# First linear attention of a four-layer decoder: the feature add moves from VectorE to GpSimd

## The chip, the cores and the metric

One core of one Trainium2 chip runs the whole kernel. The metric is the device time of one execution in microseconds (us); lower is better. The engines are called PE (TensorE), DVE (VectorE), ACT (ScalarE), POOL (GpSimd) and SP (SyncE, which issues most DMAs).

## The reference, cut to what matters

The reference is a decoder of four layers over 32 sequences of 128 tokens, 128 wide. Each layer is a self-attention, a cross-attention and a feed-forward part, each followed by a residual sum and a layer norm. The change touches only the first of these twelve parts, a causal linear attention with 16 heads of 8 elements. Its feature map is elu(x) + 1, taken of query and key. For each head the kernel forms the outer product of key features and values at every token, sums it over the tokens so far, multiplies it with the query features and divides by the same sum made with the keys alone:

```python
q, k = elu(x @ Wq.T) + 1, elu(x @ Wk.T) + 1
num[t] = q[t] @ sum_{s <= t} outer(k[s], v[s])
den[t] = q[t] . sum_{s <= t} k[s] + 1e-8
out = (num / den) @ Wo.T
x = layernorm(x + out)
```

The names above are shortened; the kernel computes elu(x) + 1 as exp(-relu(-x)) + relu(x), which is the sum of two parts that the change is about.

## The kernel before, in words

The kernel works on 8 sequences at a time, in two groups of four, and needs four turns for the 32 sequences. A turn is written out in full, layer after layer, and the four turns follow one another in one program; each engine has its own instruction stream, and semaphores order them.

In the first linear attention an item j (0 to 7) is one sequence, a 128 x 128 tile of tokens by features. Five steps make one item:

- **Projection** (PE, `project`, L286): queries, keys and values into one PSUM bank. It waits until ACT has read the item before.
- **The parts of the features** (ACT, `elu_parts`, L345 to L349): relu(-x) and relu(x) of queries and keys, a copy of the values, then the exponential in place; semaphore `a_elu`. The parts are in `a_ex` and `a_re`, two buffers each.
- **Features** (DVE, `features`, L368): one add of the two parts, 128 x 256, into `a_f`, three buffers; semaphore `a_feat`. `features(0)` and `features(1)` stand ahead of the loop, and `features(j + 2)` ahead of `heads(j)`.
- **Outer product** (POOL, L412): keys by values, 128 x 1024, both operands read with broadcast patterns; semaphore `a_outer`. It waits for `a_feat` and for an older `a_cum`, as it writes over a buffer that PE read.
- **Sum over tokens** (PE, `cumulate`, L293 and L295): a product with a triangular matrix, into two pairs of PSUM banks in turn; semaphore `a_cum`. It waits for the outer product and for `a_mul` of two items earlier.
- **Heads** (DVE, `heads`): L377 and L378 multiply PSUM sums with the queries (`a_mul` when L378 is done), L381 and L382 add up within heads, L384 adds 1e-8 to 16 numbers a row, L386 takes reciprocals, and L388 multiplies numerator and reciprocal, both in SBUF. Drains stand between dependent steps.

Behind item 6 DVE also sums and takes the moments of group 0, and POOL has two short instructions for each reciprocal standard deviation (`pool_rstd`, L239 and L241). The order within each engine is written out by hand.

Of the kernel before, what the change touches and what calls it, by code (L numbers as in the profile page):

```python
# [18 lines left out]
ALU = mybir.AluOpType  # L19
# [50 lines left out]
def build(nc, dram, cols, out, steps):  # L70

    ctx = ExitStack()
    with ctx:
# [6 lines left out]
        def signal(name, events, each=None):  # L80
            s = ctx.enter_context(nc.semaphore(name))
            sems.append(s)
            return Signal(s, events, each=each)
# [85 lines left out]
        def bcast(a, n):  # L169

            return a.rearrange("p (m o) -> p m o", o=1).to_broadcast([a.shape[0], a.shape[1], n])
# [36 lines left out]
        def dve_normalise(dve, key, g, out):  # L208
            dve.wait_ge(rstd_ready.sem, rstd_ready[key, g])
            for b in range(NB):  # L210
                i = nc.vector.tensor_scalar(out[:, b, :], y_tok[g][:, b, :], mean_var[g][:, b, 0:1],
                                            rstd[g][:, b:b + 1], ALU.subtract, ALU.mult)
            i.then_inc(x_ready.sem, 1)

        def dve_sum(dve, key, g, residual=None, twice=False):

            dve.wait_ge(sub_ready.sem, sub_ready[key, g])
            res = x_tok[g] if residual is None else residual
            if key in ("x2", "x3", L1X, L2A, L2X, L3A):
                rk = {"x2": "x1", "x3": "x2"}.get(key, key)  # L220
                dve.wait_ge(res_ready.sem, res_ready[rk, g])
            yf = y_tok[g][:, :, :].rearrange("p b d -> p (b d)")
            rf = res[:, :, :].rearrange("p b d -> p (b d)")
            if twice:
                i = nc.vector.scalar_tensor_tensor(out=yf, in0=rf, scalar=2.0, in1=bank(6 + g),
                                                   op0=ALU.mult, op1=ALU.add)
            else:
                i = nc.vector.tensor_tensor(yf, bank(6 + g), rf, ALU.add)  # L228
            i.then_inc(sub_read.sem, 1)
            dve_moments(dve, key, g)  # L230
# [6 lines left out]
        def pool_rstd(pool, key, g):  # L237
            pool.wait_ge(y_ready.sem, y_ready[key, g])
            nc.gpsimd.tensor_scalar(rstd_e[g][:, :], mean_var[g][:, :, 1], EPS, None, ALU.add)  # L239
            nc.gpsimd.drain()  # L240
            nc.gpsimd.tensor_tensor(rstd[g][:, :], rstd_e[g][:, :], minus_half[:, :], ALU.pow)\  # L241
                .then_inc(rstd_ready.sem, 1)
# [13 lines left out]
        a_ex = [c.take(2 * P) for _ in range(2)]  # L256
        a_re = [c.take(2 * P) for _ in range(2)]
        a_v = [c.take(P) for _ in range(2)]
        a_f = [c.take(2 * P) for _ in range(3)]
# [8 lines left out]
        SEQ = range(NG * NB)  # L268
        a_proj = signal("a_projected", SEQ)
        a_elu = signal("a_elu_parts", SEQ)  # L270
        a_feat = signal("a_features", SEQ)
        a_outer = signal("a_keys_values", SEQ)
        a_cum = signal("a_summed_over_tokens", SEQ)
        a_mul = signal("a_times_query", SEQ)
# [85 lines left out]
            act_copy_state(act, L0A, 0, xT[0][:, :])  # L360

        def dve_l0a(dve):
            def features(j):

                dve.wait_ge(a_elu.sem, a_elu[j])
                if j >= 3:
                    dve.wait_ge(a_cum.sem, a_cum[j - 3])
                nc.vector.tensor_tensor(a_f[j % 3], a_ex[j % 2], a_re[j % 2], ALU.add).then_inc(a_feat.sem, 1)  # L368

            def heads(j):  # L370
                g, b = divmod(j, NB)
                u = j % 2
                q = a_f[j % 3][:, 0:P]
                dve.wait_ge(a_cum.sem, a_cum[j])
                kv = ps[:, 2 + 2 * u:4 + 2 * u, :].rearrange("p k (h e d) -> p (k h) e d", e=8, d=8)
                qb = q.rearrange("p (h o d) -> p h o d", o=1, d=8).to_broadcast([P, 16, 8, 8])
                nc.vector.tensor_tensor(a_kq[u], ps[:, u, 0:P], q, ALU.mult)  # L377
                nc.vector.tensor_tensor(a_pr[u].rearrange("p (h e d) -> p h e d", e=8, d=8), kv, qb, ALU.mult)\  # L378
                    .then_inc(a_mul.sem, 1)
                nc.vector.drain()  # L380
                nc.vector.tensor_reduce(a_den[u], a_kq[u].rearrange("p (h d) -> p h d", d=8), AX.X, ALU.add)  # L381
                nc.vector.tensor_reduce(a_num[u], a_pr[u].rearrange("p (n d) -> p n d", d=8), AX.X, ALU.add)  # L382
                nc.vector.drain()
                nc.vector.tensor_scalar(a_den[u], a_den[u], 1e-8, None, ALU.add)  # L384
                nc.vector.drain()
                nc.vector.reciprocal(a_den[u], a_den[u])  # L386
                nc.vector.drain()
                nc.vector.tensor_tensor(a_o[g][:, b, :].rearrange("p (h e) -> p h e", e=8),  # L388
                                        a_num[u].rearrange("p (h e) -> p h e", e=8), bcast(a_den[u], 8), ALU.mult)\
                    .then_inc(a_on.sem, 1)  # L390

            features(0)
            features(1)
            for j in SEQ:
                if j + 2 in SEQ:
                    features(j + 2)
                heads(j)
                if j == 6:
                    dve_sum(dve, L0A, 0, x_in[0])
            if Signal.turn:  # L400
                dve.wait_ge(stored.sem, stored.past())
            dve_normalise(dve, L0A, 0, x_tok[0])
            dve_sum(dve, L0A, 1, x_in[1])

        def pool_l0a(pool):
            for j in SEQ:
                pool.wait_ge(a_feat.sem, a_feat[j])
                if j >= 2:
                    pool.wait_ge(a_cum.sem, a_cum[j - 2])
                k = a_f[j % 3][:, P:2 * P].rearrange("p (h o d) -> p h o d", o=1, d=8).to_broadcast([P, 16, 8, 8])  # L410
                v = a_v[j % 2].rearrange("p (h e o) -> p h e o", e=8, o=1).to_broadcast([P, 16, 8, 8])
                nc.gpsimd.tensor_tensor(a_kv[j % 2].rearrange("p (h e d) -> p h e d", e=8, d=8), k, v, ALU.mult)\  # L412
                    .then_inc(a_outer.sem, 1)
                if j == 7:
                    pool_rstd(pool, L0A, 0)
            pool_rstd(pool, L0A, 1)
# [2963 lines left out]
```

## Time and profile before

| | us |
|---|---|
| runs of the kernel before | 4571.74, 4585.07, 4599.38 |
| median | 4585.07 |
| the profiled execution, its own time | 4570.63 |
| the profiled execution, span from the first to the last instruction | 4569.0 |
| one feature add on DVE (L368) | 0.42 |
| one outer product on POOL (L412) | 1.95 |

The profile is of one execution. An engine's busy time is what its instructions took; an idle time is put down to what ended it. The timeline gives the start of a row, its length, the engine, the line of the kernel, the operation, what is written and read, and the shape. The chain is followed back from the last instruction, at each step to what released it.

### The profile page before, as it was taken

Reading aid. Unit: us, or ns where it says so; the run is one execution under the profiler, and the core shown is the slowest. Engines: PE = TensorE matmul, PEld = TensorE weight load, DVE = VectorE, ACT = ScalarE, POOL = GpSimd, SP = SyncE. Lnnn points to the kernel's source line nnn. Section 1 sums busy time; section 2 is a strip of 40 time slices with the busy share of each in tenths; the row PEclk is TensorE's granted clock in tenths of the full one; section 3 lists DMA queues with packets and bytes.
Section 4 is the critical chain, followed back from the end, with each engine's and each line's share of the span. In section 5 each row is a group of like instructions: output and inputs, shape, how many; then the busy total and the mean of one; then the engine's idle time right before and its main releaser. Section 6 shows DMA issues by size and latency. Waiting matters only on the chain.

```text
span 4569.0 us, 70898 instructions
## 1 busy us (share of the span) xinstructions
PE 4069.8 (89%) x26355; PEld 2374.7 (52%) x26355; DVE 2519.5 (55%) x5854; ACT 1858.5 (41%) x3464; POOL 1106.8 (24%) x1253
## 2 busy tenths in 40 slices
PE   6899989989789998988978998898897899899899
PEld 3445458743444545874344454586434445468543
DVE  5657353754665635375475563536547666354654
ACT  2334222637333423263733342336463244223545
POOL 2112022324211202232321120223332122122332
PEclk9999999999999999999998999999999999999999
DMA  3000015000100001500010000140001000024000
GB/s 109 1 4 27 8 57 169 1 20 1 63 1 4 27 8 60 166 1 20 0 64 1 4 27 8 68 158 1 20 0 64 1 4 31 29 73 128 20 1 5
DMA packets 77911, 165.72 MB, mean 36 GB/s; under 512 B 10252, under 2 KB 54028, under 8 KB 74788
## 3 DMA queue, kind: packets, MB, share of 16 engines
q1 hardware_dynamic: 57604, 144.92, 9.2%
q0 software_dynamic: 4096, 8.40, 0.6%
q10 hardware_dynamic: 15872, 7.87, 0.6%
q8 instruction: 214, 3.51, 0.3%
q14 instruction: 125, 1.02, 0.1%
HBM read 145.04 MB, written 16.12 MB: 35 GB/s over the span
## 4 chain that ended last, share of the span: by engine, by line
PE 43%; issue 33%; DVE 8%; POOL 6%; ACT 4%; POOLq 2%; DVEq 2%; DMA 0%; SPq 0%; ACTq 0%
PE ps L2794 7%; PE ps L2202 4%; PE ps L802 3%; PE ps L2493 2%; PE ps L2229 2%; POOL rstd L241 2%; PE ps L815 2%; PE ps L2743 2%; PE ps L1059 2%; PE ps L1094 1%; PE ps L1086 1%; DVE arena L1391 1%; PE ps L2787 1%; PE ps L1071 1%; PE ps L1040 1%
## 5 line engine op out<-in xcount | busy, mean ns | idle before, releaser
L239 POOL TENSOR_SCALAR rstd_e<-mean_var 128x4 f32<-128x4 f32 x120 | 27.3, 228 | 1509.7 <-DVE mean_var L205 1509.3
L1710 ACT ACTIVATE arena<-ps 77x512 f32<-77x512 f32 x384 | 196.1, 590 | 393.5 <-PE ps L1617 393.5
L188 PE MATMUL ps<-ones_bf 128*128 128x512 bf16 x1331 | 331.8, 388 | 6.5 <-DVE arena L378 3.5
L2794 PE MATMUL ps<-w_even,w_odd 128*128 128x512 f32 x640 | 305.1, 621 | 2.8 <-issue 2.8
L802 PE MATMUL ps<-xT,w_even 128*128 128x512 f32 (+1 forms) x544 | 269.3, 618 | 0.4
L2202 PE MATMUL ps<-arena,w_even 128*128 128x128 f32 x1920 | 234.7, 275 | 4.5 <-issue 3.4
L2202 PEld LDWEIGHTS ps<-arena,w_even 128*128 128x128 f32 x1920 | 223.9, 192 | 5.5 <-issue 4.5
L1903 PE MATMUL ps<-arena,w_odd 128*128 128x512 f32 x512 | 220.4, 592 | 0.0
L188 PEld LDWEIGHTS ps<-ones_bf 128*128 128x128 bf16 x1331 | 120.9, 99 | 189.6 <-issue 65.9
L886 ACT ACTIVATE arena<-ps,w_even 128x512 f32<-128x512 f32 (+1 forms) x136 | 93.4, 687 | 309.2 <-PE ps L802 309.2
L196 ACT ACTIVATE xT<-ps 128x512 f32<-128x512 f32 x96 | 57.2, 599 | 387.1 <-PE ps L182 387.1
L228 DVE TENSOR_TENSOR y_tok<-ps,x_tok 128x512 f32<-128x512 f32 x64 | 43.9, 687 | 308.9 <-PE ps L740 254.0
L2290 ACT ACTIVATE arena<-ps 128x512 f32<-128x512 f32 x152 | 90.7, 597 | 276.9 <-PE ps L2202 203.2
L1229 POOL TENSOR_TENSOR arena<-arena 128x1024 f32<-128x1024 f32 x64 | 121.4, 1897 | 326.4 <-DVE arena L1198 326.4
L2794 PEld LDWEIGHTS ps<-w_even,w_odd 128*128 128x128 f32 x640 | 119.4, 196 | 153.3 <-issue 148.5
L2351 DVE TENSOR_TENSOR arena<-ps,arena 128x512 f32<-128x512 f32 x120 | 82.9, 690 | 206.5 <-ACT arena L2290 206.0
L945 DVE SCALAR_TENSOR_TENSOR arena<-ps,w_even,arena 128x512 f32<-128x512 f32 (+1 forms) x136 | 101.5, 746 | 159.2 <-ACT arena L886 159.2
L1406 POOL TENSOR_TENSOR arena<-arena 128x1024 f32<-128x1024 f32 x64 | 121.6, 1902 | 277.4 <-DVE arena L1401 277.4
L3083 POOL TENSOR_TENSOR w_even<-w_even,arena 128x512 f32<-128x512 f32 x128 | 143.9, 1151 | 185.1 <-DVE arena L3053 101.5
L1579 PE MATMUL ps<-arena 32*128 32x308 f32 x768 | 149.0, 464 | 24.0 <-DVE arena L1757 13.7
L815 PE MATMUL ps<-arena,w_even 128*128 128x512 f32 (+1 forms) x272 | 146.4, 621 | 19.0 <-DVE arena L951 16.6
L802 PEld LDWEIGHTS ps<-xT,w_even 128*128 128x128 f32 (+1 forms) x544 | 102.9, 194 | 113.9 <-issue 109.2
(467 smaller groups left out, 9284.3 us busy)
## 6 DMA issues: line engine op xcount, KB each, us to landing
w_even<-in_w8x SPq DMA_DIRECT2D x120, 512.0 KB, 3.8
w_even<-in_w SPq DMA_DIRECT2D x4, 3313.5 KB, 11.0
w_odd<-in_w SPq DMA_DIRECT2D x4, 2824.5 KB, 9.9
w_even<-in_w SPq DMA_DIRECT2D x4, 2820.0 KB, 9.7
w_odd<-in_w SPq DMA_DIRECT2D x4, 2095.0 KB, 8.6
w_odd<-in_w SPq DMA_DIRECT2D x4, 2048.0 KB, 15.3
w_even<-sorted_rows SPq DMA_DIRECT2D x24, 256.0 KB, 3.7
expert_rows<-arena ACTq DMA_DIRECT2D x24, 256.0 KB
```

Source lines behind the costliest of these rows:

```text
L188: nc.tensor.matmul(bank(k), ones_bf[:, :], ones_bf[:, :].rearrange("p (r k) -> p r k", r=1) .to_broadcast([P, 4, P]), start=True, stop=True)
L802: mm = nc.tensor.matmul(ps[0:rows, k + i % 2, :], lhsT, xT[g][:, :], start=True, stop=True)
L815: nc.tensor.matmul(bank(6 + g), lhsT, f_hw[i % 2][0:rows, :], start=(p == 0), stop=False)\
L945: i1 = nc.vector.scalar_tensor_tensor(out=dst[0:rows, :], in0=ps[0:rows, 2 + i % 2, :], scalar=bu, in1=f_sg[i % 2][0:rows, :], op0=ALU.add ...
L1229: nc.gpsimd.tensor_tensor(b_P[i % 3], b_P[i % 3], bcast(b_sum[i % 3], P), ALU.mult).then_inc(b_nm.sem, 1)
L1406: nc.gpsimd.tensor_tensor(m["P"][u % 3], m["P"][u % 3], bcast(m["sum"][u % 3], m["nk"]), ALU.mult)\
L1579: mm = nc.tensor.matmul(ps[:, i, 0:4 * KC], m["q"][g][r:r + 32, b * P:(b + 1) * P], m["kx"][g][r:r + 32, b, :, :], start=True, stop=(L != ...
L1710: nc.scalar.activation(m["PT"][j % 2][:, c, :], bank(2 + c)[0:KC, :], ACT.Exp, scale=scale)\
L1903: mm = nc.tensor.matmul(bank(4 + n % 2), W(L1F, w)[:, k * T + c * P:k * T + (c + 1) * P], src[g][:, k, :], start=(k == 0), stop=(k == 3))
L2202: mm = nc.tensor.matmul(ps[:, 2 * k + i % 2, c * P:(c + 1) * P], e_wx[m][:, k * T + c * P:k * T + (c + 1) * P], x, start=True, stop=True)
L2794: nc.tensor.matmul(o, W(L3F, "ew2")[:, p * 384 + m * P:p * 384 + (m + 1) * P], i_hm[g][4 * (j - 1) + p], start=(p == 0), stop=False)
L3083: nc.gpsimd.tensor_tensor(i_hm[g][4 * k + p], i_h[g][p], i_mb[g][4 * k + p], ALU.mult)\
```

## The change

The feature add leaves DVE and goes to POOL, directly in front of the outer product of the same item. POOL now waits for `a_elu` itself, and, as the add writes over an `a_f` buffer that `heads` of three items earlier read queries from, for `a_mul` of that item. A drain stands between the add and the outer product. The eight adds of a turn, thirty-two in all, keep their shape and operands. No DMA is touched.

```diff
         def dve_l0a(dve):
-            def features(j):
-                dve.wait_ge(a_elu.sem, a_elu[j])
-                if j >= 3:
-                    dve.wait_ge(a_cum.sem, a_cum[j - 3])
-                nc.vector.tensor_tensor(a_f[j % 3], a_ex[j % 2], a_re[j % 2], ALU.add).then_inc(a_feat.sem, 1)
...
-            features(0)
-            features(1)
             for j in SEQ:
-                if j + 2 in SEQ:
-                    features(j + 2)
                 heads(j)
...
         def pool_l0a(pool):
             for j in SEQ:
-                pool.wait_ge(a_feat.sem, a_feat[j])
+                pool.wait_ge(a_elu.sem, a_elu[j])
+                if j >= 3:
+                    pool.wait_ge(a_mul.sem, a_mul[j - 3])
+                nc.gpsimd.tensor_tensor(a_f[j % 3], a_ex[j % 2], a_re[j % 2], ALU.add).then_inc(a_feat.sem, 1)
+                nc.gpsimd.drain()
                 if j >= 2:
                     pool.wait_ge(a_cum.sem, a_cum[j - 2])
```

## Rows read from the trace of the kernel before

**Rows 1.** The page: busy time by engine, and the chain's shares by engine.
```profile
PE 4069.8 (89%) x26355; PEld 2374.7 (52%) x26355; DVE 2519.5 (55%) x5854; ACT 1858.5 (41%) x3464; POOL 1106.8 (24%) x1253
...
PE 43%; issue 33%; DVE 8%; POOL 6%; ACT 4%; POOLq 2%; DVEq 2%; DMA 0%; SPq 0%; ACTq 0%
```
**Rows 2.** The chain in order of time, first turn: start, length, what.
```profile
34.57 0.29 DVE arena L377
...
55.71 1.95 POOL arena L412
```
**Rows 3.** The timeline, DVE, one item (the second) of the first turn.
```profile
38.37 0.42 DVE L368 TENSOR_TENSOR arena<-arena 128x256 f32<-128x256 f32 x1
38.70 0.28 DVE L377 TENSOR_TENSOR arena<-ps,arena 128x128 f32<-128x128 f32 x1
38.90 1.22 DVE L378 TENSOR_TENSOR arena<-ps,arena 128x1024 f32<-128x1024 f32 x1
...
40.41 1.21 DVE L382 TENSOR_REDUCE arena<-arena 128x128 f32<-128x1024 f32 x1
41.70 0.17 DVE L384 TENSOR_SCALAR arena<-arena 128x16 f32<-128x16 f32 x1
41.95 0.25 DVE L386 RECIPROCAL arena<-arena 128x16 f32<-128x16 f32 x1
42.27 0.29 DVE L388 TENSOR_TENSOR arena<-arena 128x128 f32<-128x128 f32 x1
...
42.82 0.28 DVE L377 TENSOR_TENSOR arena<-ps,arena 128x128 f32<-128x128 f32 x1
```
**Rows 4.** The timeline, DVE, starts of items 5 and 6.
```profile
55.55 0.28 DVE L377 TENSOR_TENSOR arena<-ps,arena 128x128 f32<-128x128 f32 x1
...
59.33 0.28 DVE L377 TENSOR_TENSOR arena<-ps,arena 128x128 f32<-128x128 f32 x1
```
**Rows 5.** The timeline, POOL, the outer product of item 3.
```profile
38.87 1.95 POOL L412 TENSOR_TENSOR arena<-arena 128x1024 f32<-128x1024 f32 x1 [2.24 <-DVE arena L368]
```
**Rows 6.** The timeline, POOL and DVE at once, in two later stretches.
```profile
106.45 1.27 POOL L704 TENSOR_TENSOR arena<-y_tok,w 128x512 f32<-128x512 f32 x1 [3.74 <-PE ps L182]
...
107.86 1.26 POOL L706 TENSOR_TENSOR arena<-arena,w 128x512 f32<-128x512 f32 x1
...
108.35 1.06 DVE L652 TENSOR_TENSOR arena<-arena 128x256 f32<-128x256 f32 x1
...
414.15 2.04 POOL L1518 TENSOR_TENSOR w_even<-arena,const 128x512 f32<-128x512 f32 x2
...
415.29 0.92 DVE L1556 CAST arena<-arena 128x16 bf16<-128x16 f32 x1
```
**Rows 7.** Single lines of DVE: count, length in ns (min/median/max), first and last start.
```profile
L652 DVE TENSOR_TENSOR arena<-arena x64: 424/426/1072, 78.2 to 3549.3; 128x256 f32<-128x256 f32 x64
...
L2041 DVE TENSOR_SCALAR arena<-arena x8: 426/427/1553, 565.1 to 3971.5; 128x512 f32<-128x512 f32 x8
...
L382 DVE TENSOR_REDUCE arena<-arena x32: 1207/1209/1220, 36.3 to 3476.2; 128x128 f32<-128x1024 f32 x32
```
**Rows 8.** Single lines of POOL, the same columns.
```profile
L1554 POOL TENSOR_TENSOR arena<-arena x64: 218/221/316, 592.0 to 4382.4; 128x16 f32<-128x16 f32 x64
...
L1518 POOL TENSOR_TENSOR w_even<-arena,const x64: 1037/1039/1079, 414.1 to 4376.4; 128x512 f32<-128x512 f32 x64
...
L3091 POOL TENSOR_TENSOR arena<-arena x32: 1259/1267/1272, 1050.6 to 4549.1; 128x512 f32<-128x512 f32 x32
```
**Rows 9.** The timeline, start of the first turn.
```profile
28.62 0.42 ACT L349 ACTIVATE arena<-arena 128x256 f32<-128x256 f32 x1
...
32.11 0.51 PEld L293 LDWEIGHTS ps<-arena,const 128*128 128x128 f32 x2
...
36.11 0.42 ACT L349 ACTIVATE arena<-arena 128x256 f32<-128x256 f32 x1
...
37.58 0.17 DVE L384 TENSOR_SCALAR arena<-arena 128x16 f32<-128x16 f32 x1
```

## The prediction, made before the changed kernel ran

> **What bounds the kernel now.** I read the page first. PE is busy 89% of the span, DVE 55%, POOL 24%, and the chain that ended last is mostly PE's [rows 1]. That average says nothing of the one stage that is changed, so I went to the chain in order of time: from 34.57 us the first linear attention of the first turn is DVE's alone, step after step, until POOL's last outer product at 55.71 [rows 2]. The timeline shows why. One item of `heads` with one feature add takes DVE from 38.70 to 42.82, that is 4.12 us, without a gap longer than a drain [rows 3]; POOL needs 1.95 us for the outer product of an item and had stood idle for 2.24 us waiting for DVE's feature add [rows 5]. So DVE sets the pace here, POOL has 2.2 us an item to spare, and POOL's product starts at 38.87 only because the add stands behind the item before. I then looked for what happens elsewhere in this trace when the two engines work at once, since the change makes them do so at other moments.
>
> **What is removed.** The last items of a turn have no add ahead of them, and one of them takes 59.33 - 55.55 = 3.78 us [rows 4]. The add thus costs DVE 4.12 - 3.78 = 0.34 us an item, less than its 0.42 us because it overlaps the next multiplication [rows 3]. Of the eight adds of a turn the first three run while DVE waits for the first sum from PE, so their removal is worth nothing. Five are on the path: 5 x 0.34 = 1.70 us a turn, 6.8 us in four turns. That is the whole gain.
>
> **What is added on POOL.** One add of 128 x 256, one drain, two waits. The trace has no such add on POOL. From below: 0.22 us for 16 columns; from above: 1.27 us for 512 columns [rows 8]. Between 16 and 512 columns the rows rise by (1.04 - 0.22)/496 = 1.65 ns to (1.27 - 0.22)/496 = 2.1 ns a column, so 240 more columns make 0.62 to 0.73 us; I take 0.67 and call it an estimate. The drain costs 0.14 us: L704 ends at 107.72 and L706, behind a drain, starts at 107.86 [rows 6]. POOL's work on an item becomes 0.67 + 0.14 + 1.95 = 2.76 us, under 3.78, so POOL does not become the bound by its busy time, and with 1.27 us it would be 3.36, still under.
>
> **What starts when.** Let S be the start of L377 of item j. L378 ends at S + 1.42, L384 starts at S + 3.00, L388 at S + 3.57, and the next item could start at S + 3.78 [rows 3, 4]. The new add of item j + 3 waits for `a_mul` of item j, that is for S + 1.42. DVE's end reaches POOL 0.08 us later (38.37 + 0.42 = 38.79, then 38.87) [rows 3, 5]. So the add runs from S + 1.50 to S + 2.17 and the outer product from S + 2.31 to S + 4.26. Before, the product started just behind the add, 0.17 us into an item, and was over at 40.82, 0.88 us ahead of L384 [rows 3, 5]: it never met L384 or L388. Now it lies over both. Queued behind the new wait on POOL are this product and all later ones; ACT waits for a product of two items earlier and PE's sum for the product itself, but POOL is two items ahead of DVE, so neither keeps DVE waiting.
>
> **Whether the two can run at once.** Here the trace decides. L652 is a DVE product of two SBUF operands and takes 0.43 us; started 0.49 us into POOL's L706 it took 1.06 us [rows 6, 7]. POOL's row ends at 109.12, and 109.41 - 0.43 = 108.98: DVE began to work 0.14 us ahead of the recorded end of POOL. A cast of only 16 columns did the same behind the second L1518 (0.92 us at 415.29), and L2041, an add of a constant with one SBUF operand, went from 0.43 to 1.55 us [rows 6, 7]. A reduction doesn't suffer: L382 overlaps the end of POOL's product by 0.4 us (40.41 against 40.82) and stays within 1.21 to 1.22 us in all 32 [rows 3, 5, 7]. So I expect L388, with two operands in SBUF, to wait for POOL, and L384 as well, which is like L2041 but 16 columns wide; no row shows L384 itself meeting POOL.
>
> The Trainium skill (SBUF — State Buffer, Who interferes with whom) says the same as a rule: a GpSimd instruction and a VectorE instruction with two SBUF inputs, or a copy, cast or `tensor_scalar` in a two-port mode, exclude each other, and the second one waits out the first in full. By that rule L384 waits and the sum is the one below; by the rows on 16 columns alone, of which none is a `tensor_scalar`, it might not, and the sum would be the second rival's. The trace agrees with the rule but for 0.14 us, by which DVE starts ahead of the end of POOL's row.
>
> **The sum.** For an item whose product lies over L384: L384 starts at S + 4.26 - 0.14 = S + 4.12 in place of S + 3.00, which is 1.12 us late, and L386, L388 and the next item follow at their old distances, with POOL already done. The item takes 3.78 + 1.12 = 4.90 us. POOL then waits for the next `a_mul`, so the pattern repeats. It holds for items 1 to 4 (adds of items 4 to 7): 4 x 1.12 = 4.48 us. Items 5 to 7 have no POOL work behind them.
>
> Item 0 needs the start of the turn. ACT's first exponential ends at 29.04 [rows 9], so POOL's first add runs 29.12 to 29.79 and its product 29.93 to 31.88; PE loads for the first sum at 32.11 [rows 9], so item 0 of `heads` is not late. POOL goes on without a pause: product 1 to 34.60, product 2 to 37.32, and add 3 (its exponential ends at 36.53 [rows 9]) from 37.28 to 37.95. L384 is due at 37.58 [rows 9], inside that add: it starts at 37.81, L388 is due at 38.39, and by then product 3 (38.09 to 40.04) holds DVE off: L388 starts at 39.90 in place of 38.14 (34.57 + 3.57), and the item is about 1.75 us late. If DVE wins that race, by 0.3 us, item 0 loses only 0.1 us and item 1 some 1.6, and the turn is 1.2 us better. In all a turn loses 1.75 + 4.48 = 6.23 us and gains 1.70: +4.5 us, four turns +18.1 us. With an add of 0.22 us, worked through in the same way, the turn loses 4.1 (+10 us in all), with 1.27 us it loses 8.9 (+29 us). Behind item 7 everything in the turn waits for DVE's result, so nothing takes the delay back. The profiled execution's own time is 4570.6 us, which makes 4588.7; it lies 14.4 us under the median of the runs, 4585.07, and against that median I forecast 4603 us, 0.4% more.
>
> The Trainium skill (GPSIMD Engine Reference, Engine selection) puts a two-input elementwise operation on GpSimd at about twice VectorE's time; by that the add would be 0.84 us, an estimate from its figure, and the sum about +21 us.
>
> **The rivals.**
> 1. *The engines don't disturb each other here* (the other side). Then L384 and L388 keep their places, and only the 1.70 us a turn remain: -6.8 us, 4578. For it: L382 runs unharmed beside POOL, and L384 moves 16 columns. Against it: L652, doubled by a POOL row just like these [rows 6, 7]. It decides if POOL's product ends, or lets go, before S + 3.00, that is 1.1 us earlier than worked out.
> 2. *Only L388 is held, L384 is not.* L388 is due at S + 3.57 and can start at S + 4.12: 0.55 us for each of four items, 2.2, and 0 to 1.7 for item 0, as it comes within 0.1 us of product 3. Less 1.70 that is +0.5 to +2.2 us a turn, +2 to +9 us: 4587 to 4594. For it: no row of a 16-column constant add under POOL. Against it: L2041 and the cast.
> 3. *POOL's add costs as much as its dearest rows.* At 1.27 us the sum is +29 us, 4614. For it: the steep start of such rows (0.22 us for 16 columns, 1.27 for 512) [rows 8]. Against it: half the columns.
>
> **How the numbers follow.** The forecast, +13 to +23 us, gets 0.60; rival 1 gets 0.12, rival 2 0.15, rival 3 0.13. The range must reach from rival 1 to rival 3, and a little beyond as the runs of before themselves differ by 27.7 us: 4574 to 4626. The forecast's own range is 4598 to 4608. A difference of 0.5% (22.9 us) is about what a measurement can tell from no change, and my forecast lies just under it. Slower by more: rival 3, and a share of the forecast whose upper end and measured spread cross the line, 0.30 together. Faster by more: none of the cases reaches it, only the spread of the runs, 0.05. Within 0.5%: 0.65.
>
> **What would show it.** In the changed profile: DVE's L368 gone; POOL's add at 0.62 to 0.73 us; L384 lengthened from 0.17 to some 1.3 us in items 1 to 4 of each turn, ending 0.03 us behind the product; starts of L377 4.9 us apart there and 3.78 in the items behind; L388 long in item 0. I am wrong if L384 stays at 0.17 us (rival 1 or 2, told apart by L388), if POOL waits for anything but `a_mul` from item 3 on, or if the time lost in this stage, about 4.5 us a turn, is not what the span has gained.

## The result and the profile after

The changed kernel took 4618.87 us (median of 6 runs, 4613.38 to 4622.73) against 4583.31 us before: ratio 1.0076, 95% interval 1.0053 to 1.0100. Run again on two other occasions, 7 runs each, it took 4608.95 (1.0059, 1.0038 to 1.0080) and 4611.42 us (1.0040, 1.0019 to 1.0062). The mean of the 20 runs is 4612.5 us, 25 us above the mean of 84 further runs of the kernel before, taken on those occasions and with the experiments (4587.2); the first six lie at the upper end. The change thus makes the kernel slower by about 0.55%. Seven lines left the file above the heads, so L370 to L381 of the changed kernel are L377 to L388 of before; its add on POOL is L399 and its outer product L405.

The page, with the two lines that answer to [rows 1], shows little: DVE lost 32 instructions and yet is busy for 15 us more, and PE, with the same number of products, for 51 us more.

```profile
PE 4120.5 (89%) x26355; PEld 2400.8 (52%) x26355; DVE 2534.3 (55%) x5822; ACT 1858.1 (40%) x3464; POOL 1131.1 (24%) x1285
...
PE 45%; issue 32%; DVE 8%; POOL 6%; ACT 4%; POOLq 2%; DVEq 2%; DMA 0%; ACTq 0%
```

The timeline shows DVE's side. First come lines of item 0 in the first turn and all but L374 of item 2, which answers to [rows 3]; then the starts of items 5 and 6, which answer to [rows 4]; then items 0 and 1 in the second turn.

```profile
38.06 0.46 DVE L377 TENSOR_SCALAR arena<-arena 128x16 f32<-128x16 f32 x1
...
38.91 1.83 DVE L381 TENSOR_TENSOR arena<-arena 128x128 f32<-128x128 f32 x1
...
45.69 0.28 DVE L370 TENSOR_TENSOR arena<-ps,arena 128x128 f32<-128x128 f32 x1
45.89 1.21 DVE L371 TENSOR_TENSOR arena<-ps,arena 128x1024 f32<-128x1024 f32 x1
...
47.40 1.21 DVE L375 TENSOR_REDUCE arena<-arena 128x128 f32<-128x1024 f32 x1
48.68 1.43 DVE L377 TENSOR_SCALAR arena<-arena 128x16 f32<-128x16 f32 x1
50.18 0.25 DVE L379 RECIPROCAL arena<-arena 128x16 f32<-128x16 f32 x1
50.51 0.29 DVE L381 TENSOR_TENSOR arena<-arena 128x128 f32<-128x128 f32 x1
50.72 0.28 DVE L370 TENSOR_TENSOR arena<-ps,arena 128x128 f32<-128x128 f32 x1
...
60.78 0.28 DVE L370 TENSOR_TENSOR arena<-ps,arena 128x128 f32<-128x128 f32 x1
...
64.56 0.28 DVE L370 TENSOR_TENSOR arena<-ps,arena 128x128 f32<-128x128 f32 x1
...
1182.52 0.29 DVE L370 TENSOR_TENSOR arena<-ps,arena 128x128 f32<-128x128 f32 x1 [6.97 <-PE ps L295]
...
1186.49 0.28 DVE L370 TENSOR_TENSOR arena<-ps,arena 128x128 f32<-128x128 f32 x1
...
1189.48 1.87 DVE L377 TENSOR_SCALAR arena<-arena 128x16 f32<-128x16 f32 x1
...
1191.96 0.28 DVE L370 TENSOR_TENSOR arena<-ps,arena 128x128 f32<-128x128 f32 x1
```

And POOL's side of the same moments:

```profile
37.76 0.73 POOL L399 TENSOR_TENSOR arena<-arena 128x256 f32<-128x256 f32 x1
38.64 1.95 POOL L405 TENSOR_TENSOR arena<-arena 128x1024 f32<-128x1024 f32 x1 [0.16 <-issue]
...
47.25 0.73 POOL L399 TENSOR_TENSOR arena<-arena 128x256 f32<-128x256 f32 x1 [2.20 <-DVE arena L371]
48.13 1.95 POOL L405 TENSOR_TENSOR arena<-arena 128x1024 f32<-128x1024 f32 x1 [0.16 <-issue]
...
1185.70 0.72 POOL L399 TENSOR_TENSOR arena<-arena 128x256 f32<-128x256 f32 x1
```

In item 2 the add starts when L371, the big product, has ended, and the outer product covers 48.13 to 50.08. The add of 1e-8 to 16 columns, due at 48.68, is recorded with 1.43 us in place of 0.17 and ends at 50.11. All that follows moves with it: the item takes 50.72 - 45.69 = 5.03 us, where it took 4.12 [rows 3]. Without POOL's work behind it an item takes 64.56 - 60.78 = 3.78 us, as before [rows 4]. L375, the reduction, runs beside the same two POOL rows and keeps its 1.21 us.

How long the whole stage takes is read from stretches between ACT's first L345 of a turn and DVE's second residual sum (L228), for each of the four turns. The columns are the stretch, its length, busy time (and count) of PE, PEld, DVE, ACT and POOL, the granted clock (1 is 2.4 GHz, and it is either that or half of it, so 0.90 means a fifth of the stretch at 1.2 GHz), and DMA. Before:

```profile
27.72:72.76 45.04, 34.48 (x122) 17.27 (x120) 33.62 (x78) 11.76 (x35) 16.85 (x10) 0.97 0.02 7
1163.68:1209.83 46.15, 33.76 (x122) 17.14 (x120) 34.50 (x81) 13.04 (x36) 16.85 (x10) 0.97 0.10 26
2302.69:2348.50 45.81, 34.15 (x122) 17.40 (x120) 34.73 (x81) 13.04 (x36) 16.93 (x11) 0.95 0.09 26
3436.25:3481.60 45.35, 33.09 (x122) 16.46 (x120) 34.61 (x82) 13.04 (x36) 16.85 (x10) 0.98 0.10 26
sum 182.35, PE 135.48 PEld 68.26 DVE 137.47 ACT 50.88 POOL 67.48; mean PE 33.87 PEld 17.07 DVE 34.37 ACT 12.72 POOL 16.87
```

After:

```profile
27.76:78.12 50.36, 38.42 (x122) 19.56 (x120) 37.46 (x69) 11.75 (x35) 22.57 (x18) 0.90 0.02 6
1174.67:1224.75 50.08, 37.55 (x122) 18.50 (x120) 37.16 (x74) 13.03 (x36) 22.47 (x18) 0.90 0.09 24
2318.18:2367.92 49.74, 37.56 (x122) 18.21 (x120) 37.17 (x73) 13.04 (x36) 22.48 (x18) 0.90 0.09 24
3458.26:3508.00 49.74, 37.56 (x122) 18.24 (x120) 37.40 (x73) 13.04 (x36) 22.49 (x19) 0.90 0.09 24
sum 199.92, PE 151.09 PEld 74.52 DVE 149.18 ACT 50.86 POOL 90.02; mean PE 37.77 PEld 18.63 DVE 37.30 ACT 12.71 POOL 22.50
```

The stage lost 199.92 - 182.35 = 17.6 us, against 18.1 forecast; in two more profiled executions of the changed kernel it took 198.1 and 199.4 us. The two profiled spans differ by 48.0 us (4617.0 against 4569.0), so 30 us of this pair lie outside the stage, where not one instruction was changed. The sums over the four stretches behind the stages, before and then after, show what grew there:

```profile
sum 4358.93, PE 3930.67 PEld 2304.08 DVE 2379.68 ACT 1805.17 POOL 1037.45; mean PE 982.67 PEld 576.02 DVE 594.92 ACT 451.29 POOL 259.36
...
sum 4389.32, PE 3965.79 PEld 2323.95 DVE 2382.79 ACT 1804.76 POOL 1039.21; mean PE 991.45 PEld 580.99 DVE 595.70 ACT 451.19 POOL 259.80
```

PE is busy for 35 us more with the same number of products, DVE, ACT and POOL for 3 us more at most. The granted clock, averaged over the span, was 0.953 against 0.965. The runs of the kernel before show what that is worth: of its 84 runs the ten with a clock of 0.964 or more took 4573.5 us in the mean and the nine with 0.956 or less 4602.4 us, the same kernel each time. The profiled execution of before, at 0.965, was like the former. That is why the pair of profiles differs by more than the runs do.

### The profile page after: what moved, and what is told of

Same layout as the page of the kernel before. It is cut to its first block, busy times and chain, and to the rows that moved or that the text cites. A ratio compares the mean times of both kernels' runs of the same rounds, so it can differ in the third digit from the quotient of the medians.

```text
span 4617.0 us, 70906 instructions
## 1 busy us (share of the span) xinstructions
PE 4120.5 (89%) x26355; PEld 2400.8 (52%) x26355; DVE 2534.3 (55%) x5822; ACT 1858.1 (40%) x3464; POOL 1131.1 (24%) x1285
## 4 chain that ended last, share of the span: by engine, by line
PE 45%; issue 32%; DVE 8%; POOL 6%; ACT 4%; POOLq 2%; DVEq 2%; DMA 0%; ACTq 0%
PE ps L2787 6%; PE ps L2195 4%; PE ps L795 3%; PE ps L2486 2%; PE ps L2222 2%; PE ps L808 2%; PE ps L2736 2%; POOL rstd L241 2%; PE ps L1052 2%; PE ps L1087 1%; PE ps L1079 1%; DVE arena L1384 1%; PE ps L1064 1%; PE ps L2780 1%; PE ps L1033 1%
## 5 line engine op out<-in xcount | busy, mean ns | idle before, releaser
L228 DVE TENSOR_TENSOR y_tok<-ps,x_tok 128x512 f32<-128x512 f32 x64 | 43.9, 686 | 308.9 <-PE ps L733 254.0
```

## The experiments

### GpSimd's add waits for the whole of heads

```diff
-                    pool.wait_ge(a_mul.sem, a_mul[j - 3])
+                    pool.wait_ge(a_on.sem, a_on[j - 3])
                 nc.gpsimd.tensor_tensor(a_f[j % 3], a_ex[j % 2], a_re[j % 2], ALU.add).then_inc(a_feat.sem, 1)
```

> One wait of the changed kernel is replaced: from item 3 on GpSimd's add waits until the whole of heads of three items earlier is done (after L381 of the changed kernel) and not only its big product. The engines then no longer meet from item 3 on: the add and the outer product need about 0.73 + 0.16 + 1.95 = 2.84 us from 0.1 us into an item, and the 16-column add of VectorE is due at 3.00 us. Theory (the loss in this stage is VectorE waiting for GpSimd): items of 3.8 us in place of 5.03, L377 back at 0.17 us, the stage about 1 us a turn shorter than before the change, so -4 us in the stage and about 4580 us, if nothing else changes. Rival (GpSimd's own work or its added wait is the loss): items stay at 5 us or more, 4618 us or above. Of the some 18 us that the change lost outside the stage: if they come from any shift of this stage, they may stay in part (4580 to 4600 us); if they come from the waiting, they go.

Measured: 4581.21 us, ratio to the kernel before 0.9979 (0.9961 to 0.9998). The timeline, POOL and DVE, of one item:

```profile
46.25 0.28 DVE L370 TENSOR_TENSOR arena<-ps,arena 128x128 f32<-128x128 f32 x1
...
49.25 0.17 DVE L377 TENSOR_SCALAR arena<-arena 128x16 f32<-128x16 f32 x1
...
50.03 0.28 DVE L370 TENSOR_TENSOR arena<-ps,arena 128x128 f32<-128x128 f32 x1
...
46.48 0.73 POOL L399 TENSOR_TENSOR arena<-arena 128x256 f32<-128x256 f32 x1 [0.94 <-DVE arena L381]
47.37 1.95 POOL L405 TENSOR_TENSOR arena<-arena 128x1024 f32<-128x1024 f32 x1 [0.16 <-issue]
```

The same add and product run on POOL, later by two thirds of an item. The product ends at 49.32, L377 is due at 49.25 and keeps its 0.17 us, as DVE is let in 0.14 us ahead of the end of POOL's row. The item takes 3.78 us, and the stage 175.1 us in four turns, 7.2 us less than before the change: the forecast gain of 6.8 us is there when the engines hardly meet. POOL's own work and its longer wait cost nothing. The same kernel once more, on another occasion:

> The changed kernel whose add waits until heads of three items earlier is done, once more, to tell whether it beats the kernel before: by the stage it is 7 us shorter (175.1 us against 182.3 us in the profiles), 4579 us, ratio 0.9985; if its clock is that of the kernel before the ratio lies between 0.997 and 0.9995, and if its first result was chance it is 1.000 or above.

Measured: 4576.47 us, ratio 0.9972 (0.9957 to 0.9988). Over 24 runs it is 9.4 us below the kernel before. This version beats both kernels.

### Only the outer product waits

```diff
                 if j >= 2:
                     pool.wait_ge(a_cum.sem, a_cum[j - 2])
+                if j >= 3:
+                    pool.wait_ge(a_on.sem, a_on[j - 3])
```

> The changed kernel with one wait more: GpSimd's add keeps its wait for the big product of three items earlier, and only the outer product waits, from item 3 on, until heads of three items earlier is done. The add of 0.73 us then lies under VectorE's reductions, from 1.50 to 2.23 us into an item, and the outer product from 0.2 to 2.1 us into the next one, 0.9 us ahead of L377 of the changed kernel. Theory (only the 16-column add and the product of two SBUF operands wait for GpSimd, the reductions don't): items of 3.78 us from item 1 on, the stage as long as in the kernel whose add waits for heads, within 0.5 us a turn, and 4575 to 4585 us. Rival (the reductions suffer too): items longer than 4 us.

Measured: 4582.66 us, ratio 1.0000 (0.9984 to 1.0017). Items take 3.77 to 3.79 us from item 1 on (but for one of 4.13 in the second turn), and the stage 176.9 us. So the reductions do run freely beside POOL's add. The big product, with one operand in PSUM, lies, but for its first 0.03 us, under the outer product (now L407) and keeps its 1.22 us, as DVE's and POOL's timeline show:

```profile
47.56 1.22 DVE L371 TENSOR_TENSOR arena<-ps,arena 128x1024 f32<-128x1024 f32 x1
...
47.59 1.95 POOL L407 TENSOR_TENSOR arena<-arena 128x1024 f32<-128x1024 f32 x1 [1.15 <-DVE arena L381]
```

The stage gained 5.5 us and the time did not: the mean granted clock of the 12 runs was 0.958, where the kernel before has 0.960. What holds it down is not shown.

### Without the 16-column add

```diff
-                nc.vector.drain()
-                nc.vector.tensor_scalar(a_den[u], a_den[u], 1e-8, None, ALU.add)
                 nc.vector.drain()
                 nc.vector.reciprocal(a_den[u], a_den[u])
```

> The changed kernel without the 16-column add of 1e-8 (L377 and its drain are left out, so the denominator lacks its 1e-8). Theory (VectorE's product of two SBUF operands waits for GpSimd just as the add of a constant did): the wait moves to L381 of the changed kernel, which starts 0.14 us ahead of the end of the outer product: items 1 to 4 take about 4.45 us in place of 5.03, items 5 and 6 about 3.53 in place of 3.78; the stage is some 3 us a turn shorter than in the changed kernel, about 4606 us. Rival (only the one-operand add has to wait): items of 3.53 us everywhere, 6.7 us a turn less, about 4592 us.

Measured: 4595.29 us, ratio 1.0025 (1.0007 to 1.0043). The timeline of one item, in which the product of two SBUF operands is now L379 and the outer product L403:

```profile
43.70 0.28 DVE L370 TENSOR_TENSOR arena<-ps,arena 128x128 f32<-128x128 f32 x1
...
47.01 1.22 DVE L379 TENSOR_TENSOR arena<-arena 128x128 f32<-128x128 f32 x1
48.15 0.28 DVE L370 TENSOR_TENSOR arena<-ps,arena 128x128 f32<-128x128 f32 x1
...
46.13 1.95 POOL L403 TENSOR_TENSOR arena<-arena 128x1024 f32<-128x1024 f32 x1 [0.16 <-issue]
```

The wait has moved to L379: 1.22 us in place of 0.29, and the item takes 48.15 - 43.70 = 4.45 us, as expected (item 1 takes 4.91, in every turn). The stage took 186.0 us in four turns, 13.9 less than in the changed kernel, where some 12 were expected. The whole time came out lower than the 4606 us expected; the mean of the 12 runs is 4597.1 us, 10.5 above that of the kernel before on the same chip, of which the stage explains 3.6. Both instructions have to wait for POOL; whichever comes first pays, and the second rival of the prediction (only the product waits) is out: the small add alone had made it 5.03.

### VectorE slowed by itself

```diff
                 nc.vector.tensor_reduce(a_num[u], a_pr[u].rearrange("p (n d) -> p n d", d=8), AX.X, ALU.add)
+                if j in (1, 2, 3, 4):
+                    nc.vector.tensor_reduce(a_spare, a_pr[u].rearrange("p (n d) -> p n d", d=8), AX.X, ALU.add)
```

This is the kernel before, with the reduction done twice; `a_spare` is 128 new columns.

> The kernel before with VectorE made slower by itself: in items 1 to 4 of every turn the reduction of 1024 to 128 columns is done a second time, into a spare buffer, so nothing of GpSimd's work moves into VectorE's. Items 1 to 4 take about 4.12 + 1.2 = 5.3 us, the stage about 4.8 us a turn longer than before, 19 us in all, much the same as the 17.6 us that the changed kernel loses in it. Theory (the rest of the loss, some 18 us outside the stage, follows from the stage being longer, by way of TensorE's granted clock): 4583 + 19 + about 18 = 4620 us, mean granted clock about 0.953. Rival (the rest belongs to GpSimd and VectorE waiting for each other, or to the instructions moved): 4602 us, granted clock as before.

Measured: 4599.12 us, ratio 1.0028 (1.0009 to 1.0046). The items take 5.24 us, the stage 200.1 us, 17.8 more than before and nearly as much as the changed kernel. The time rose by 13 us against the runs of the kernel before on the same chip (means; standard error 3), not by 37: a longer stage alone does not bring the loss outside it. The first theory of that loss fell here.

### Fillers for TensorE inside the stage

```diff
                 if j + 3 in SEQ:
                     project(j + 3)
+                if 1 <= j <= 4:
+                    pe_hold(6, 7)
```

> The changed kernel with TensorE kept busy inside the stage: seven filler products behind the sums of items 1 to 4, which write an unused bank. VectorE's items stay at 5.03 us, so the stage keeps its 17.6 us. Theory (the rest of the loss comes from TensorE's granted clock, which falls in this stage because TensorE's gaps in it have grown): the clock stays up in the stage and about 18 us come back, 4600 us. Rival (the clock falls elsewhere, or the rest has nothing to do with the clock): 4619 us, as the changed kernel.

Measured: 4595.75 us, ratio 1.0027 (1.0008 to 1.0047), mean clock 0.961; DVE's items stayed at 5.03 us and the stage at 199.9 us, while the clock within the stage rose from 0.90 to between 0.93 and 0.97. As this was compared with runs of the changed kernel from another occasion, it was run again beside the changed kernel on one chip:

> The changed kernel with seven fillers behind the sums of items 1 to 4 once more, now beside the changed kernel itself on the same chip. Theory (the granted clock that falls in the stage's gaps costs the changed kernel some 10 to 15 us elsewhere): 4599 us and a clock of 0.961, against 4610 to 4618 us and 0.953 without fillers. Rival (the first comparison was chance): the two within 4 us of each other.

> The changed kernel a third time, as the partner of the one with fillers: 4610 to 4618 us, clock 0.953.

Measured: with fillers 4609.23 us, 1.0028 (1.0011 to 1.0044), clock 0.9585; without, 4611.42 us, 1.0040 (1.0019 to 1.0062), clock 0.955. Side by side the means differ by 3 us, that is the rival's outcome. Over all runs (24 with fillers, mean 4602.6 us; 20 without, 4612.5) it is 10 us, with a standard error of 3. The control:

```diff
                 if j + 3 in SEQ:
                     project(j + 3)
+                if 1 <= j <= 4:
+                    pe_hold(6, 4)
```

> A control: the kernel before with fillers in the same stage, four products behind the sums of items 1 to 4, as much as fits in TensorE's gaps there. VectorE's items stay at 4.12 us and the stage at 182 us in all. If fillers in this stage help any kernel by keeping the granted clock up, this one gains too, some 10 us, to about 4575 us. If the changed kernel's loss outside the stage comes of its own longer gaps in the stage, which the kernel before doesn't have, this one stays at 4586 us within 4 us, with the clock at 0.960.

Measured, on the kernel before: 4585.07 us, 0.9994 (0.9979 to 1.0009). Fillers as such gain nothing there. With them the changed kernel is 15 us (standard error 2) above the kernel before, which is about what its stage loses.

### The end of the stage moved

In the changed kernel, one or two reductions more in item 7, and five fillers more for each ahead of the last projections, to keep TensorE's idle time there as it was; the lines for one:

```diff
-                    pe_hold(2, 22)
+                    pe_hold(2, 27)
...
+                for n in range(1 if j == 7 else 0):
+                    nc.vector.tensor_reduce(a_spare[n], a_pr[u].rearrange("p (n d) -> p n d", d=8), AX.X, ALU.add)
```

> The changed kernel with the end of the stage moved by about 1.15 us: VectorE reduces once more into a spare buffer in item 7, and TensorE's filler products ahead of the last projections go from 22 to 27, so that TensorE's idle time there stays as it was. Four turns of 1.15 us make 4.6 us more, 4623 us, if the loss outside the stage is a fixed cost of the change. Theory (the loss outside the stage depends on where the later idle times of TensorE fall against the falls of its granted clock, which in the changed kernel stand at the same place in every turn): the time is not that of the changed kernel plus 4.6 us, but lower, anywhere from 4600 to 4615 us, with a clock above 0.953.

> The same with two more reductions and 32 filler products, so that the end of the stage moves by about 2.3 us a turn. Fixed cost: 4619 + 9.2 = 4628 us. Theory (place against the falls of the clock): lower than that by 10 us or more, 4600 to 4618 us.

> The changed kernel once more, unaltered, beside the three others. If its loss of 35 us is its own, the time is again 4613 to 4623 us, some 32 us above the kernel before on the same chip, with a mean granted clock of 0.951 to 0.955; if the six runs were drawn from one tail, the median comes nearer to 4604 us (4586 and the 17.6 us of the stage).

Measured: 4612.83 us (1.0066, 1.0040 to 1.0092), 4625.78 us (1.0088, 1.0061 to 1.0116), and the changed kernel beside them 4608.95 us. The stage of the profiled executions was 204.5, 208.5 and 198.1 us. By the medians the time goes up by 4 and by 17 us, by the means it falls by 2 and rises by 15, with standard errors of 5 and 6. The 4613 us of the first shift lie in the range that the theory gave, but so does the changed kernel beside it, so that they decide nothing; the second shift is well above its range. The theory that the changed kernel had only met an unlucky place gets no support here, though the first shift alone does not refute it.

## Why the prediction came out as it did

The forecast was 4603 us and 0.4% slower; it is 4612.5 us over 20 runs and 0.55%; the first six gave 0.76%. Both lie beyond the half per cent within which I had put 65%; "slower by more" had 30%.

- **The gain of 1.70 us a turn**: right. With the meeting avoided the stage was 7.2 us shorter in four turns, 6.8 forecast.
- **POOL's add at 0.67 us**: 0.725 us in the mean (0.721 to 0.731, 32 of them), at the upper end of the 0.62 to 0.73 worked out from [rows 8]. The gap of the drain was 0.16, not 0.14, and the add starts at S + 1.56, not S + 1.50. These (0.06 + 0.02 + 0.06, rounded) are the 0.13 us by which an item is longer than the 4.90 forecast.
- **L384 and L388 both wait for POOL**: right, and shown from both sides, by L377 of after at 1.43 us and, with it gone, by the product at 1.22 us. The 0.14 us ahead of the end of POOL's row were seen again (50.11 - 0.17 = 49.94 against 50.08). The Trainium skill (SBUF — State Buffer, Who interferes with whom) states as a rule that a `tensor_scalar` in a two-port mode is shut out like an operation on two SBUF operands. The trace agrees, here with an add of 16 columns; in which mode that add ran no row shows.
- **Item 0**: half wrong. I had POOL win the race for L384 in every turn, which costs 1.75 us. In the first turn it did (0.46 us there, and 1.83 us at L381). In the three others DVE was first, by 0.18 us in the second turn (L377 due at 1182.52 + 3.00 = 1185.52, the add on POOL at 1185.70): item 0 took 3.97 us (1182.52 to 1186.49), and item 1 paid with 5.47 (1186.49 to 1191.96), the branch that the forecast had named and left out of the sum.
- **The sum of the stage**: near, by luck. With DVE first in three turns the forecast would have been 18.1 - 3 x 1.2 = 14.5 us; the longer items and a first item that began 0.4 us later in the first turn brought it to 17.6. It came so near to 18.1 only because these made up for the races that DVE won. Luck, too, is POOL's win in the first turn: the add came 0.48 us later than forecast (37.76, not 37.28) and L384 was due just as much later (38.06, not 37.58). In another profiled execution of the changed kernel DVE was first in that turn too (item 0 took 3.85 us), in a third POOL was (5.88 us). Nor does `a_mul` start POOL's work of item 4, as the sum has it, but only from item 5 on: in the first turn the add of item 4 came behind ACT's exponential, in the other three POOL's own queue had not yet run out.
- **"Nothing takes the delay back"**: true, but I added nothing either. The step that missed is that the sum ended at the stage, and the prediction's own last sign of being wrong, a span that gains something else than the stage loses, did show. Of the 25 us some 17.6 are the stage's, and about 8 come from layers that the change doesn't touch. They go with TensorE's granted clock: over all 20 runs it was 0.954, against 0.960, which makes 424 us at half clock in a run against 366. Of these 58 us more some 26 lie in the stage, which has 36 to 40 us at half clock in the three profiled executions of the changed kernel and 12 before. There they cost next to nothing: the stage takes 199.9 us at a clock of 0.90 and also, with fillers, at 0.93 to 0.97. The other 32 us or so, at the 0.34 us for each that the last section gives, make 11 us, an estimate that is near the 8. Outside the stage nearly all that differs goes with the clock: over the 14 profiled executions of all kernels the time there goes from 4383.9 to 4434.1 us and follows the time at half clock there, 303 to 430 us, within 6 us of a straight line.
- **What stays open**: why the clock is lower in the other layers too. Fillers in the gaps of the stage bring the mean clock back to 0.960 and the time down by 10 us (standard error 3), which speaks for those gaps; but side by side on one chip the difference was 3 us, and the shifts gave no pattern. Two more kernels speak against the gaps. VectorE slowed by itself has 35 us at half clock in the stage, nearly as many as the changed kernel, and no such loss outside it. The version without the 16-column add has 13 there, hardly more than before the change, and yet lost about 7 us outside the stage (10.5 less 3.6; standard error 3). The cause is not shown.

## What to carry to other kernels

Moving work from DVE to an idle POOL is paid for not by POOL's busy time but by which DVE instructions then lie under POOL's rows: an operation on two SBUF operands, or a one-operand add or cast between SBUF tiles, waits for the end of the POOL instruction, even if it has only 16 columns, while reductions and operations with a PSUM operand go on. The wait that starts POOL's work decides this: with the same work started two thirds of an item later the change was worth -0.2 to -0.3% in place of +0.55%. And where a difference of half a per cent counts, one profiled pair is not enough: compare the stage in the profiles and the total over many runs.

## What the runs showed that I had not expected

The 84 runs of the kernel before, unchanged, spread from 4566.0 to 4611.3 us, with mean granted clocks from 0.967 to 0.954, the faster runs at the higher clocks; this is a range of 1.0%, larger than the change's whole effect. Across all kernels that ran, a microsecond more at half clock (worked out from each run's span and mean clock, with a term of its own for each kernel) went with 0.34 us more time. The race of item 0 was decided by 0.3 us at most, in the first turn one way or the other from execution to execution, and in the next three turns for DVE each time.
